# Attention batches written out, queries read in place, softmax scale folded into the query projection

## The edit

The hardware loops over pairs of batches become Python loops on all four engines, so that every pair is written out. The scores read the queries from `q_parts`, where the projection left them, and `q_slot`, its copies and its semaphore go. The projection's two activations multiply by the softmax scale and add a bias scaled by a new small VectorE instruction. The exponential then needs no scale, and the maximum is written negated by the reduction itself, without the multiply by -SCALE.

```diff
-            with pool.Fori(1, NB // 2 - 1) as p:
+            for p in range(1, NB // 2 - 1):
                 pair(p, False, False)
...
+                act.wait_ge(s_bq, 1)
-                nc.scalar.activation(q_full[:, q % 2], ps[:, 6 + q % 2], ACT.Identity, bias=bqk[:, 0:1])
+                nc.scalar.activation(q_full[:, q % 2], ps[:, 6 + q % 2], ACT.Identity, bias=bq_scaled[:], scale=SCALE)
                 nc.scalar.activation(q_hi[:, q * QUAD:(q + 1) * QUAD], ps[:, 6 + q % 2].rearrange("p (b s) -> p b s", s=S),
-                                     ACT.Identity, bias=bqk[:, 0:1]).then_inc(s_qf, 1)
+                                     ACT.Identity, bias=bq_scaled[:], scale=SCALE).then_inc(s_qf, 1)
...
-                                                ACT.Exp, bias=shift[:, half, i:i + 1], scale=SCALE)
+                                                ACT.Exp, bias=shift[:, half, i:i + 1])
...
-            def query_slot(b, slot):
-
-                if not (isinstance(b, int) and b < 2):
-                    wait_apart(act, s_score, 2 * b - 2)
-                nc.scalar.activation(q_slot[:, slot], q_parts[:, :, bass.ds(b, 1)].bitcast(F32).rearrange("p c b s -> p c (b s)"),
-                                     ACT.Copy).then_inc(s_q_slot, 1)
...
-                    if n % 2 == 0 and not last:
-                        query_slot(2 * p + 2 + n // 2, n // 2)
-
-            act.wait_ge(s_ql, 1)
-            query_slot(0, 0)
-            query_slot(1, 1)
-            act.wait_ge(s_ql, NQ)
...
             dve.wait_ge(s_in_w, 64)
+            nc.vector.tensor_scalar(bq_scaled[:], bqk[:, 0:1], SCALE, 0.0, ALU.mult, ALU.add).then_inc(s_bq, 1)
...
-                nc.vector.tensor_reduce(top[:, half].rearrange("p (g j) -> p g j", j=J), score, AX_X, ALU.max).then_inc(s_top, 1)
-                dve.wait_ge(s_top, u + 1)
-                nc.vector.tensor_scalar(shift[:, half], top[:, half], -SCALE, 0.0, ALU.mult, ALU.add).then_inc(s_shift, 1)
+                nc.vector.tensor_reduce(shift[:, half].rearrange("p (g j) -> p g j", j=J), score, AX_X, ALU.max,
+                                        negate=True).then_inc(s_shift, 1)
...
-                    pe.wait_ge(s_q_slot, b + 1)
+                    pe.wait_ge(s_ql, b // QUAD + 1)
...
-                        last = nc.tensor.matmul(ps_score[:, g, 0:J * KEYS], q_slot[rows, slot, qp],
+                        last = nc.tensor.matmul(ps_score[:, g, 0:J * KEYS], q_parts[rows, qp, b],
```

## The computation

```python
# cross attention, 16 heads of width 8
q = split(layernorm(x) @ wq.T + bq); k = split(ctx @ wk.T + bk); v = split(ctx @ wv.T + bv)
score = einsum('bhqd,bhkd->bhqk', q, k) / sqrt(8)
x = x + merge(softmax(score) @ v) @ wo.T + bo
# then four rounds of a mixture of four experts, the two best of a gate, hidden width 512
cur = layernorm(x)
for r in range(4):
    cw = weights of the top 2 of cur @ Wg[r] + bg[r]
    cur = cur + sum_e cw[e] * (gelu(cur @ W1[e] + b1[e]) @ W2[e] + b2[e])
x = x + cur
```

## Baseline

| | before |
|---|---|
| median of 3 runs | 568.02 us (565.21 to 568.19) |
| time of the profiled execution | 567.49 us |
| span in the profile | 565.4 us |
| mean granted TensorE clock | 0.867 |
| TensorE matmul busy | 516.2 us (91%) |
| VectorE busy | 421.9 us (75%) |
| ScalarE busy | 402.5 us (71%) |
| GpSimd busy | 77.4 us (14%) |
| TensorE between 60 and 100 us | 36.29 us busy, granted clock 0.50 |
| TensorE between 260 and 400 us | 140.00 us busy, granted clock 1.00 |

### Profiler output for the unedited kernel

How to read it: one execution, slowest core, us unless ns; L and a number is a source line. 1 busy time by engine, 2 the same in 40 slices (tenths; PEclk the granted TensorE clock), 3 DMA queues, 4 the chain that set the end, 5 groups by cost and what they waited for, 6 DMA issues and landing times.

```text
span 565.4 us, 8518 instructions
## 1 busy us (share of the span) xinstructions
PE 516.2 (91%) x2800; PEld 422.1 (75%) x2800; DVE 421.9 (75%) x695; ACT 402.5 (71%) x640; POOL 77.4 (14%) x149
## 2 busy tenths in 40 slices
PE   4528988889888999999999999999999999999994
PEld 4317777778777787888778788778878877878883
DVE  5776889888888668768777686876877768685674
ACT  3628878877855867767776776776777677677771
POOL 4782444444211000000000000000000000000000
PEclk9755555555586999999999999999999999999998
DMA  8100000000000400300300210030030020003101
GB/s 242 53 0 2 1 0 0 1 0 0 0 2 0 151 0 3 148 1 1 151 0 0 103 46 0 1 148 0 0 150 0 0 112 38 1 1 150 37 1 37
DMA packets 8219, 22.38 MB, mean 40 GB/s; under 512 B 1211, under 2 KB 6024, under 8 KB 7176
## 3 DMA queue, kind: packets, MB, share of 16 engines
q1 hardware_dynamic: 8200, 22.13, 10.9%
HBM read 20.95 MB, written 1.18 MB: 39 GB/s over the span
## 4 chain that ended last, share of the span: by engine, by line
PE 78%; DVE 7%; POOL 5%; issue 3%; ACT 2%; DMA 2%; SPq 2%; POOLq 1%; DVEq 0%; ACTq 0%
PE ps L815 21%; PE ps L817 21%; PE ps L816 21%; PE ps L881 7%; PE ps L870 4%; POOL curs_r L276 2%; PE ps L971 2%; DMA w12s<-in_w 2%; PE ps L893 1%; DVE shift L586 1%; DVE xn L523 1%; POOL v_rest L286 1%; DVE stats L512 1%; POOL v_slot L288 1%; POOL v_slot L284 1%
## 5 line engine op out<-in xcount | busy, mean ns | idle before, releaser
L464 ACT ACTIVATE hid_or<-ps,b1s 128x1024 f32<-128x1024 f32 x128 | 143.1, 1118 | 94.7 <-PE ps L817 94.7
L718 DVE TENSOR_TENSOR shared_r<-hid_or,shared_r 128x1024 fp32r<-128x1024 f32 x128 | 156.2, 1222 | 71.9 <-ACT shared_r L467 71.1
L467 ACT ACTIVATE shared_r<-hid_or 128x1024 fp32r<-128x1024 f32 x128 | 135.8, 1061 | 4.1
L815 PE MATMUL ps<-shared_r,w_hi 128*128 128x512 f32 x256 | 103.3, 403 | 1.2 <-DVE shared_r L718 0.7
L815 PE MATMUL ps<-curs_r,w_hi 128*128 128x512 f32 x256 | 102.6, 401 | 0.0
L816 PE MATMUL ps<-curs_r,w_lo 128*128 128x512 f32 x256 | 102.2, 399 | 0.0
L817 PE MATMUL ps<-curs_r,w_hi 128*128 128x512 f32 x256 | 102.1, 399 | 0.0
L816 PE MATMUL ps<-shared_r,w_lo 128*128 128x512 f32 x256 | 101.5, 396 | 0.0
L817 PE MATMUL ps<-shared_r,w_hi 128*128 128x512 f32 x256 | 101.5, 396 | 0.0
L727 DVE SCALAR_TENSOR_TENSOR x_or_y<-ps,b2s,shared 128x512 f32<-128x512 f32 x64 | 45.1, 746 | 31.6 <-PE ps L817 30.7
L394 ACT ACTIVATE shared<-ps,shift 128x77 f32<-128x77 f32 x256 | 57.9, 336 | 9.4 <-DVE shift L586 9.4
(11 more groups left out here) (116 smaller groups left out, 479.5 us busy)
## 6 DMA issues: line engine op xcount, KB each, us to landing
shared<-cw_dram SPq DMA_DIRECT2D x8, 2048.0 KB, 7.1
x_or_y<-in_x SPq DMA_DIRECT2D x4, 256.0 KB, 5.7
w12s<-in_w SPq DMA_DIRECT2D x1, 1024.0 KB, 6.1
out<-xb SPq DMA_DIRECT2D x4, 256.0 KB, 2.5
ctx_all<-in_ctx_t SPq DMA_DIRECT2D x1, 616.0 KB
wqkv<-in_w_qkv SPq DMA_DIRECT2D x1, 192.0 KB
cw_dram<-cw_t SPq DMA_DIRECT2D x8, 16.0 KB, 1.4
wo<-in_w_o SPq DMA_DIRECT2D x1, 64.0 KB, 5.1
```

The costliest lines, as they stand in the source:

```text
L464: nc.scalar.activation(hid[:, c % 2], ps_h[:, c % 2], ACT.Gelu_apprx_tanh, bias=b1s[:, c:c + 1]).then_inc(s_gelu, 1)
L467: nc.scalar.activation(hid_hi[:, c % RING], hid[:, c % 2], ACT.Copy).then_inc(s_hi, 1)
L718: nc.vector.tensor_tensor(hid_lo[:, c % RING], hid[:, c % 2], hid_hi[:, c % RING].bitcast(F32), ALU.subtract).then_inc(s_lo, 1)
L815: nc.tensor.matmul(dst, w_hi, a_lo, start=start, stop=False)
```

## On the chip

The edit saved 3.2% of the run time.

The changed kernel took 549.06 us (median of 4 runs, 547.96 to 549.36) against 566.86 us before (565.21 to 568.19): a ratio of 0.968, 95% interval 0.965 to 0.972. Its profiled execution has a span of 547.1 us, against 565.4.

What follows compares the result with a forecast made beforehand. TensorE was taken to set the pace in the batch loop and to bound the layers after it. Terms 8.9 + 1.5 + 6.6 = 17 us, about 16 kept, gave 552 us, range 545 to 558.

Steps and rivals of the forecast that it cites:

- ScalarE's copy and not GpSimd's key slot stalls TensorE: Batch loop, every second unit: ScalarE's 0.40 us query copy releases the scores; without it both units take about 3.4 us.
- this wait is worth 10.4 us: Attention batches: 8.9 us of idle between 60 and 160 us, plus about 1.5 for batches 2, 3 and the last.
- removing the multiply wins 6.6 us at the start: Start: without the first shift multiply, exponentials can start at about 35.1 instead of 41.7; the 6.6 us should stay won.
- 0.2 us elsewhere: Shift multiply of 128x8: claimed to take 0.2 us away from the start, against 6.24 us for the first one.
- the multiply waits for GpSimd: Start: the first shift multiply takes 6.24 us while GpSimd subtracts 128x2048 for 4.49 us.
- nothing else takes over: Batches: key slot for batch 2 ends at 41.6, before needed; ScalarE, about 3.0 us per unit, could give some back.
- denser work could change when the clock rises: Batch loop: TensorE runs at half clock; denser work could shift the clock's rise in either direction; no size given.
- The rival: Written-out streams cost instruction waits and the clock rises later, first expert layers at half clock: 573 us; slower: 0.02.

## Looking back

### Why the prediction was right, and what it mis-sized

**The outcome and its main cause.** The kernel became 17.8 us faster (566.86 to 549.06), because two waits in which TensorE stood still in the attention batches went or shrank: the wait for ScalarE's copy of the queries in front of every batch from the third on (0.56 to 0.75 us each) went, and the wait in front of the third unit, behind one blocked VectorE multiply, shrank from 9.19 to 2.89 us. The scores' starts of the two traces add up: 0.9 us up to the first scores (0.4 of it is already there at the last query product, as executions differ), 6.3 us from the first unit to the third, 11.0 us from there to the last, 18.1 us in all, and from the last scores to the end both take the same (412.2 us before, 412.0 after). That this last part came out alike is in part luck: in the four other traces of this case it took between 410.4 and 413.3 us. The forecast was 552 us, with a range of 545 to 558.

**That ScalarE's copy and not GpSimd's key slot stalls TensorE: right, shown.** The key slot is GpSimd's masked copy of a batch's keys. The profile before named it at the stall of 0.73 us. The prediction went by the program's order instead, in which that slot is the next batch's. With the copy alone put back into the changed kernel it took 557.95 us, 8.9 more, TensorE again waited 0.56 us per batch, and the profile named the copy; GpSimd's work was in both kernels the same. In the changed kernel a key slot of this kind ends at 98.11, 0.58 us after the batch's scores have started at 97.53.

**That this wait is worth 10.4 us: size about right, partly by luck, and cause incomplete.** The trace gives 11.0 us from the third unit to the last. The forecast added 8.9 us of idle time between 60 and 160 us and 1.5 for the copies of batches 2 and 3 and the last. But the 8.9 already hold the last one (0.73 us, in front of the scores at 149.79), and the two others are 0.56 us each, so the idle time is 10.0 us in all. Against that, a stall costs more than the idle time shown: a batch with 0.73 to 0.75 us of idle became 0.81 us shorter (7.64 to 6.83). So the first error (0.4 us too much) hides part of the second (about 1 us too little). Of the 11.0 us the copy is worth 8.8 (107.40 against 98.56 us from the third unit to the last, with the copy put back and without), 14 times 0.63. The other 2.1 us came from writing the loops out: the kernel before, only written out, stalled 0.56 us where the loop stalled 0.73 to 0.75. That kernel took 566.18 us against 567.38 (ratio 0.998, 0.995 to 1.000), too little for the runs to show; the 2.1 us are read from the traces. The prediction put the whole stall down to the copy. Whether writing out is worth anything once the copy is gone was not tried.

**That removing the multiply wins 6.6 us at the start: right within 0.3 us for the whole change, mis-sized as a part.** From the first scores to those of the third unit it was 10.35 us before and 4.04 after, 6.3 us less. But with the multiply alone put back, the kernel took 553.51 us, only 4.5 more. Dropping the copies ahead of the loop starts the scores 0.5 us sooner after the last query product (2.03 us behind it instead of 2.49), so the first multiply slips in ahead of GpSimd's long subtraction in 0.17 us, and only the second one is caught, for 5.80 us, while TensorE has the third unit's scores and turns to do: 3.33 us of standstill in front of the fourth unit, instead of the 6.3 us (9.19 less 2.89) that the first one cost. So the parts don't add up: put back one at a time they cost 8.9 and 4.5 us, and 17.1 with both put back (the kernel before, written out, at 566.18), 3.7 more than their sum. That kernel also has the softmax scale in its old place. The move of the scale was not run by itself; an exponential took 0.336 us before and 0.333 after. The reading that the multiply takes "0.2 us elsewhere" was not right either: beside GpSimd's work others took 0.69, 0.78 and 2.10 us in the kernel before, which cost TensorE nothing that the trace shows.

**That the multiply waits for GpSimd: right, shown.** In the kernel before, the multiply of 6.24 us starts 0.41 us ahead of the subtraction, together with GpSimd's add of the output bias, and ends at 41.60, just behind GpSimd's key slot:

```profile
35.36 0.45 POOL L295 TENSOR_TENSOR xb<-x_or_y,bo 128x128 f32<-128x128 f32 x1
...
40.22 1.35 POOL L276 TENSOR_TENSOR curs_r<-shared_r,head_mask 128x308 fp32r<-128x308 f32 x2
```

With the multiply in and the subtraction moved to 69.5 us, the multiply beside its old place took 1.35 us instead of 5.80, and a VectorE product beside its new place took 3.38 us instead of 0.29. The Trainium skill, "SBUF — State Buffer", section "Who interferes with whom", says that a VectorE operation of this kind with operands in SBUF can take the port pair shared with GpSimd, as can one with two SBUF inputs while GpSimd reads, that the later one to issue is blocked until the other ends, and that a reduction doesn't contend here. The traces agree on which operations are blocked: the multiply and the product of two SBUF operands were, while the reduction with the negation, which took the multiply's place, ran at 0.80 us beside the subtraction as elsewhere. They go further on how long: the multiply of the kernel before was held by GpSimd instructions that started after it.

**That nothing else takes over: right.** ScalarE, with some 3.0 us of work in a unit, stays just behind TensorE, which was busy 70.00 of 70 us between 60 and 130 us, against 63.33 before. The key slot for batch 2 was over by about 41.2 us, and the scores that need it started at 42.91 without a wait, as forecast.

**That denser work could change when the clock rises: no effect in the two traces compared.** The granted clock stayed at 0.50 through the denser batches and rose behind the last scores in both, and the part behind them took 412.2 and 412.0 us. Since it varied by 2.9 us over the six traces, an effect of a microsecond or two can't be excluded. The rival, instruction streams too long when written out and a clock that rises later, with a result of 573 us, had no trace: the scores of the written-out loop start every 3.41 us, as the best unit before did, and the kernel before, only written out, took 566.18 us.

The 2.9 us by which the forecast was too high are 0.8 us of the sum (17 against the 17.8 measured), 1 us that the forecast kept back from it, and 1.1 to 1.2 us of the base (568.0 us then, 566.9 with the further execution).

### What to carry to other kernels

A short operation in an engine's queue can hold up another engine although it is itself only 0.4 us: look at what stands in front of it in program order, and read the operand where it already lies if the address can be written as a constant. Where the profile names a releaser, check by the code's counts that this piece of work is the one waited for; two pieces of work that end within 0.1 us of each other can't be told apart by time. Keep VectorE operations that are blocked beside GpSimd (here the multiply in SBUF and the product of two SBUF operands) out of the stretch in which GpSimd has its longest row of work, or fold them into a reduction. Don't add up the worth of parts that lie on the same stretch: here two parts cost 13.4 us one at a time and 17.1 together.

### What the runs showed of the hardware beyond what was expected

- The blocked VectorE operation did not always get in between two GpSimd instructions. In the kernel with the multiply put back it waited from 35.25 to 41.05 us, over the subtraction (to 39.70) and the key slot behind it (to 41.02), though these are separate instructions. The multiply took as long as GpSimd's whole row of work, 5.80 us, and not as the 4.50 us instruction. In the kernel before it was the same with 6.24 us, over the bias add, the subtraction and the key slot. At another place of the kernel with the multiply put back (58.80 us) it was over after 0.34 us, at 59.14, although GpSimd's row of work went on to 60.77. When it gets in between is open.
- TensorE was shown as busy without a gap while its clock stood at the lower level. From 60 to 130 us of the changed kernel it was busy 70.00 us of 70 with scores, turns and values, and the granted clock was 0.50, that is 1.2 GHz. In the kernels before and after it rose only after the last scores: in the changed kernel it was 0.50 from 100 to 135 us, the last scores started at 135.07, and from 145 to 155 us it was 1.00. The Trainium skill, "TensorE: Matmul & The Clock Gate", section "What's actually happening", sets the level by how busy the engine has been; the busy time of the profile alone does not tell the level here. Why is open, no run was made for it.
- A wait on a value held in a register, in the hardware loop, seems to add about 0.2 us between the release and the matmul: 0.23 us after the copy's end in the loop, 0.06 us written out. That is a reading of two traces and was not isolated.
